# An eight-core transformer block kernel: 2 KB bulk transfers, new engine orders, and a last drive by channel halves

## The edit

Four things. The loads of w_map, w_fc and w_proj read tensors that the host lays out as pieces of 512 floats, 2 KB, per partition, instead of one run of 16 or 8 KB. In `answer_state`, the flag that starts a bank's accumulation is set on even steps only, so `own` of an even step may stand behind `qs` of the next. All four order lists are new; of TensorE's the region around the first steps is shown. The last window's drive goes by channel halves, the second into the state's bank, and its spikes, sum and store follow by halves.

```diff
@@ PE_ORDER, the region of steps 0 to 3
-    k1 1@2, v1 1@0, beta 1@1, k_tok 0@4, v_tok 0@3, q0 0@1, yb 2@2, yl 2, k_tok 1@4, q1 1@0, gram 1@1, v0 1@3, score 0@1,
-    q0 1@4, beta 2@2, k0 2@3, v1 2@2, qn 0@1, q1 2@0, v_tok 1@3, q0 2@1, k1 2@4, yb 3@2, solve 0, score 1@4, own 0, add 0,
-    h 3@0, v0 2@3, qn 1@0, qs 1, ks 1, yl 3, map 0@4, solve 1, v0 3@3, v1 3@1, add 1, own 1, beta 3@0, k1 3@2, ks 2, qs 2,
+    k1 1@2, v1 1@0, beta 1@1, k_tok 0@4, v_tok 0@3, q0 0@1, q0 1@2, q1 1@4, v0 1@0, yb 2@3, k_tok 1@1, gram 1@0, yl 2,
+    yb 3@0, k0 2@3, qn 0@4, score 0@1, k1 2@2, v_tok 1@4, beta 2@3, q1 2@1, q0 2@2, score 1@3, solve 0, h 3@1, v1 2@3,
+    add 0, qn 1@1, own 0, qs 1, ks 1, yl 3, v0 2@1, solve 1, k1 3@3, k0 3@0, add 1, beta 3@2, own 1, v0 3@4, qs 2, ks 2,
...
-            sp.dma_start(map_w, w_map).then_inc(map_loaded, 16)
+            sp.dma_start(region[:, :].rearrange("p (j x) -> p j x", x=PIECE), w_map.rearrange("j p x -> p j x")).then_inc(map_loaded, 16)
             sp.dma_start(maskT[:, :, :], mask_map).then_inc(map_loaded, 16)
             sp.dma_start(WoT[:, :, :], w_o).then_inc(late_loaded, 16)
-            sp.dma_start(WfcT[:, :, :], w_fc).then_inc(late_loaded, 16)
-            sp.dma_start(WprojT[:, :, :], w_proj).then_inc(late_loaded, 16)
-            for g in range(NW):
+            sp.dma_start(WfcT[:, :, :].rearrange("p k f -> p (k f)").rearrange("p (j x) -> p j x", x=PIECE), w_fc.rearrange("j p x -> p j x")).then_inc(late_loaded, 16)
+            sp.dma_start(WprojT[:, :, :].rearrange("p f c -> p (f c)").rearrange("p (j x) -> p j x", x=PIECE), w_proj.rearrange("j p x -> p j x")).then_inc(late_loaded, 16)
+            for g in range(NW - 1):
                 sp.wait_ge(out_ready, g + 1)
                 sp.dma_start(out[g].rearrange("p a b t -> p (a b t)"), out_sb[:, g % 2, :]).then_inc(out_stored[g % 2], 16)
+            for a in range(CB):
+                sp.wait_ge(out_ready, NW + a)
+                sp.dma_start(out[NW - 1, :, a, :, :].rearrange("p b t -> p (b t)"), out_sb[:, (NW - 1) % 2, a * P:(a + 1) * P]
+                             ).then_inc(out_stored[(NW - 1) % 2], 16)
             for r in range(2):
-                sp.wait_ge(out_stored[r], 16 * (NW // 2))
+                sp.wait_ge(out_stored[r], 16 * (NW // 2 + r * (CB - 1)))
...
+            def count_spikes(spikes_of, g, here):
+                count = counts[:, g % 2, here]
+                n = tick(dve.tensor_scalar(count, spikes_of, edges[0], None, ALU.is_gt))
+                for e in edges[1:]:
+                    after(n)
+                    n = tick(dve.scalar_tensor_tensor(out=count, in0=spikes_of, scalar=e, in1=count,
+                                                      op0=ALU.is_gt, op1=ALU.add))
+                after(n)
+                return count.rearrange("p (x t) -> p x t", t=WIN)
+
             def spikes(g):
-                if g == NW - 1:
-                    wait_full(dve, ("drive", g))
-                    spikes_of = ring_bank(("drive", g))[:, 0:C]
-                else:
-                    evicted(dve, ("drive", g))
-                    spikes_of = drive[:, g % 2, :]
-                count = counts[:, g % 2, :]
+                evicted(dve, ("drive", g))
                 if g >= 2:
                     dve.wait_ge(out_ready, g - 1)
-                a = tick(dve.tensor_scalar(count, spikes_of, edges[0], None, ALU.is_gt))
-                for e in edges[1:]:
-                    after(a)
-                    a = tick(dve.scalar_tensor_tensor(out=count, in0=spikes_of, scalar=e, in1=count,
-                                                      op0=ALU.is_gt, op1=ALU.add))
-                after(a)
+                count = count_spikes(drive[:, g % 2, :], g, slice(0, C))
                 if g >= 2:
                     dve.wait_ge(out_stored[g % 2], 16 * (g // 2))
                 dve.scalar_tensor_tensor(
-                    out=out_sb[:, g % 2, :].rearrange("p (x t) -> p x t", t=WIN), in0=count.rearrange("p (x t) -> p x t", t=WIN),
-                    scalar=1.0 / NUM_STEPS, in1=window(g).rearrange("p a b t -> p (a b) t"),
-                    op0=ALU.mult, op1=ALU.add).then_inc(out_ready, 1)
+                    out=out_sb[:, g % 2, :].rearrange("p (x t) -> p x t", t=WIN), in0=count, scalar=1.0 / NUM_STEPS,
+                    in1=window(g).rearrange("p a b t -> p (a b) t"), op0=ALU.mult, op1=ALU.add).then_inc(out_ready, 1)
+
+            def last_spikes(a):
+                g = NW - 1
+                here = slice(a * P, (a + 1) * P)
+                if a == 0:
+                    dve.wait_ge(out_ready, g - 1)
+                    wait_full(dve, ("drive", g))
+                    count = count_spikes(ring_bank(("drive", g))[:, 0:P], g, here)
+                    dve.wait_ge(out_stored[g % 2], 16 * (g // 2))
+                else:
+                    dve.wait_ge(last_full, 1)
+                    count = count_spikes(banks[:, STATE, 0:P], g, here)
+                dve.scalar_tensor_tensor(
+                    out=out_sb[:, g % 2, here].rearrange("p (x t) -> p x t", t=WIN), in0=count, scalar=1.0 / NUM_STEPS,
+                    in1=window(g)[:, a, :, :], op0=ALU.mult, op1=ALU.add).then_inc(out_ready, 1)
...
-                                         state[:, s % 2, a * B + b, :], start=(a == 0), stop=False, skip_group_check=True)
+                                         state[:, s % 2, a * B + b, :], start=(a == 0 and s % 2 == 0), stop=False, skip_group_check=True)
...
-                for f in range(j * per, (j + 1) * per):
+                if g < NW - 1:
+                    for f in range(j * per, (j + 1) * per):
+                        for a in range(CB):
+                            last = pe.matmul(dst[:, a * P:(a + 1) * P], WprojT[:, f, a * P:(a + 1) * P], hid[:, g % 2, f, :],
+                                             start=(f == 0 and a == 0), stop=(f == FB - 1), skip_group_check=True)
+                    if j:
+                        filled(name, last)
+                else:
                     for a in range(CB):
-                        last = pe.matmul(dst[:, a * P:(a + 1) * P], WprojT[:, f, a * P:(a + 1) * P], hid[:, g % 2, f, :],
-                                         start=(f == 0 and a == 0), stop=(f == FB - 1), skip_group_check=True)
-                if j:
-                    filled(name, last)
+                        half = dst[:, 0:P] if a == 0 else banks[:, STATE, 0:P]
+                        for f in range(j * per, (j + 1) * per):
+                            last = pe.matmul(half, WprojT[:, f, a * P:(a + 1) * P], hid[:, g % 2, f, :],
+                                             start=(f == 0), stop=(f == FB - 1), skip_group_check=True)
+                        if j and a == 0:
+                            filled(name, last)
+                    if j:
+                        last.then_inc(last_full, 1)
...
+    def in_pieces(w):
+        return w.reshape(P, -1, 512).transpose(1, 0, 2)
+
...
-        "w_map": a["L0_cond2_weight"].reshape(groups, C // rows, rows, C).transpose(0, 2, 1, 3).reshape(P, C // rows, C),
+        "w_map": in_pieces(a["L0_cond2_weight"].reshape(groups, C // rows, rows, C).transpose(0, 2, 1, 3).reshape(P, -1)),
-        "w_fc": split(a["L0_ffn_W_fc"]),
-        "w_proj": split(a["L0_ffn_W_proj"]),
+        "w_fc": in_pieces(split(a["L0_ffn_W_fc"])),
+        "w_proj": in_pieces(split(a["L0_ffn_W_proj"])),
```

More of the change, by code:

```diff
@@ L31 @@
     h 0@0, yb 0@1, yl 0, k0 0@2, k1 0@3, v0 0@4, h 1@0, beta 0@1, q1 0@2, h 2@3, yb 1@0, yl 1, gram 0@1, v1 0@4, k0 1@3,
-    k1 1@2, v1 1@0, beta 1@1, k_tok 0@4, v_tok 0@3, q0 0@1, yb 2@2, yl 2, k_tok 1@4, q1 1@0, gram 1@1, v0 1@3, score 0@1,
-    q0 1@4, beta 2@2, k0 2@3, v1 2@2, qn 0@1, q1 2@0, v_tok 1@3, q0 2@1, k1 2@4, yb 3@2, solve 0, score 1@4, own 0, add 0,
-    h 3@0, v0 2@3, qn 1@0, qs 1, ks 1, yl 3, map 0@4, solve 1, v0 3@3, v1 3@1, add 1, own 1, beta 3@0, k1 3@2, ks 2, qs 2,
-    k0 3@4, solve 2, map 1@0, add 2, own 2, v_tok 2@3, qs 3, ks 3, map 2@1, solve 3, oT 0@0, map 3@1, own 3, k_tok 2@0,
@@ L36 @@
[L36 to L45, removed]
@@ L46 @@
-    driveb 5, z 7@1, driveb 6, fc0 7@3, fc0b 7, fc1 7@4, fc1b 7, drive 7@0, driveb 7"""
-ACT_ORDER = """
[L49 to L58, removed]
@@ new lines @@
+    k1 1@2, v1 1@0, beta 1@1, k_tok 0@4, v_tok 0@3, q0 0@1, q0 1@2, q1 1@4, v0 1@0, yb 2@3, k_tok 1@1, gram 1@0, yl 2,
+    yb 3@0, k0 2@3, qn 0@4, score 0@1, k1 2@2, v_tok 1@4, beta 2@3, q1 2@1, q0 2@2, score 1@3, solve 0, h 3@1, v1 2@3,
+    add 0, qn 1@1, own 0, qs 1, ks 1, yl 3, v0 2@1, solve 1, k1 3@3, k0 3@0, add 1, beta 3@2, own 1, v0 3@4, qs 2, ks 2,
+    v1 3@1, solve 2, v_tok 2@2, map 0@4, add 2, own 2, map 1@1, ks 3, oT 0@4, qs 3, solve 3, map 2@1, own 3, add 3,
+    gram 2@4, map 3@1, score 2@3, k_tok 2@0, qs 4, ks 4, x2 0@4, q0 3@1, solve 4, oT 1@4, v_tok 3@0, x2 1@3, z_tok 0@4,
@@ new lines @@
```

(47 more changed lines are left out.)

## The program it belongs to

```python
y = x @ W_base.T + b_base + 2.0 * einsum('bter,eor,be->bto', x @ As, Bs, cond)     # low-rank experts
q, k, v = (silu(short_conv(y @ W.T, taps)) for W, taps in ...)                    # 4 taps along time
q, k = l2norm(q), l2norm(k)                                                        # per head, 16 heads of 16
beta = sigmoid(y @ Wb.T)
for t in range(256):                                                               # delta rule
    v_new = (v_t - k_t S) * beta_t
    S = S + outer(k_t, v_new)
    o_t = (q_t / 4) S
x = x + rmsnorm_per_head(o) * o_norm_w @ Wo.T
z = x @ w_bot.T + bias        # w_bot[b] = sum_g cond[b, g] * weight[g] * mask
d = relu(z @ W_fc.T) ** 2 @ W_proj.T                                               # 256 -> 1024 -> 256
x = x + spikes(d) / 5         # 5 steps of a leaky threshold unit: five comparisons of d with fixed edges
```

## Where the time went without the edit

| | before |
|---|---|
| median of three runs | 221.86 us (207.49 to 223.32) |
| profiled execution, its own time | 209.33 us |
| its span, slowest core (page) | 206.6 us |
| spans of cores 0 to 7 | 202.6, 201.2, 201.8, 206.6, 199.7, 206.8, 205.0, 201.7 us |
| mean granted clock of cores 0 to 7 | 0.995, 0.994, 0.997, 0.992, 0.994, 0.986, 0.994, 0.999 |
| busy: PE, PEld | 192.8, 164.0 us |
| busy: DVE, ACT, POOL | 117.3, 103.2, 108.2 us |

### One profiled run, no edit

One profiled execution on the slowest core, in us unless ns is written; L12 is line 12 of the kernel. 1 busy time (PEld: TensorE's weight loads), 2 busy tenths in 40 slices (PEclk: granted clock), 3 DMA queues, 4 the chain that ended last, 5 costly groups with the idle time before them and its releaser, 6 DMA issues.

```text
span 206.6 us, 11313 instructions; the slowest of 8 cores (199.7 to 206.8 us)
## 1 busy us (share of the span) xinstructions
PE 192.8 (93%) x5140; PEld 164.0 (79%) x5140; DVE 117.3 (57%) x262; ACT 103.2 (50%) x203; POOL 108.2 (52%) x154
## 2 busy tenths in 40 slices
PE   7779997999899999899999999999999999999990
PEld 2557774777787879687988888889889999898990
DVE  0147793399995756984348643489333736250534
ACT  2049598497969279855517432233532232364240
POOL 8100399889888743998895799875031050000000
PEclk9999996999999999999999999999999999999999
DMA  4699970000000000000000000000000000000010
GB/s 117 170 205 322 330 295 8 5 3 5 3 3 6 3 3 6 3 6 3 3 8 30 3 6 3 3 32 3 29 3 6 29 3 8 29 0 3 0 51 25
DMA packets 3934, 9.18 MB, mean 44 GB/s; under 512 B 688, under 2 KB 2224, under 8 KB 3504
## 3 DMA queue, kind: packets, MB, share of 16 engines
q1 hardware_dynamic: 3312, 7.88, 12.7%
q10 hardware_dynamic: 576, 0.59, 0.9%
HBM read 7.42 MB, written 1.05 MB: 41 GB/s over the span
## 4 chain that ended last, share of the span: by engine, by line
PE 82%; DMA 7%; DVE 6%; issue 2%; SPq 1%; ACT 0%; ACTq 0%
PE banks L1032 15%; PE banks L1044 15%; PE banks L875 8%; PE banks L849 7%; PE banks L971 5%; PE banks L927 5%; DMA xT<-x 4%; PE banks L990 4%; PE banks L1013 4%; PE banks L1002 4%; DVE acc L423 3%; DMA WbaseT<-w_base 3%; PE banks L942 3%; PE banks L910 2%; PE banks L824 2%
## 5 line engine op out<-in xcount | busy, mean ns | idle before, releaser
L423 DVE SCALAR_TENSOR_TENSOR acc<-banks,col,acc 128x256 f32<-128x256 f32 x72 | 34.2, 482 | 9.8 <-ACT acc L628 8.1
L1032 PE MATMUL banks<-zT,WfcT 128*128 128x128 f32 x256 | 32.9, 279 | 0.3 <-issue 0.3
L378 POOL TENSOR_TENSOR o_root<-o_var,cst 128x16 f32<-128x16 f32 x7 | 20.3, 2901 | 24.1 <-DVE o_var L539 12.7
L1044 PE MATMUL banks<-hid,WprojT 128*128 128x128 f32 x256 | 32.2, 279 | 0.0
L1032 PEld LDWEIGHTS banks<-zT,WfcT 128*128 128x128 f32 x256 | 30.1, 192 | 1.1 <-issue 0.4
L1044 PEld LDWEIGHTS banks<-hid,WprojT 128*128 128x128 f32 x256 | 29.7, 192 | 1.0 <-issue 0.4
L849 PE MATMUL banks<-yT,WqkvT 128*128 128x268 f32 x96 | 26.2, 405 | 1.3 <-ACT yT L616 0.9
L772 ACT ACTIVATE hid<-banks 128x512 f32<-128x512 f32 x16 | 9.5, 596 | 27.0 <-PE banks L1032 27.0
L297 POOL TENSOR_TENSOR lower<-lower,low_tmp 128x28 f32<-128x28 f32 (+6 forms) x56 | 20.5, 366 | 4.4
L356 POOL TENSOR_TENSOR length<-key_ss,cst 128x32 f32<-128x32 f32 x4 | 21.7, 5424 | 0.1
L295 POOL TENSOR_TENSOR low_tmp<-lower 128x28 f32<-128x28 f32 (+6 forms) x56 | 19.1, 342 | 4.2
(11 more groups left out here) (99 smaller groups left out, 326.4 us busy)
## 6 DMA issues: line engine op xcount, KB each, us to landing
region<-w_map SPq DMA_DIRECT2D x1, 2048.0 KB, 13.6
xT<-x SPq DMA_DIRECT2D x4, 256.0 KB, 7.1
WfcT<-w_fc SPq DMA_DIRECT2D x1, 1024.0 KB, 16.6
WprojT<-w_proj SPq DMA_DIRECT2D x1, 1024.0 KB, 19.2
out<-out_sb SPq DMA_DIRECT2D x8, 128.0 KB, 1.7
WqkvT<-w_qkv SPq DMA_DIRECT2D x3, 256.0 KB, 6.1
WbaseT<-w_base ACTq DMA_DIRECT2D x1, 256.0 KB, 6.2
maskT<-mask_map SPq DMA_DIRECT2D x1, 256.0 KB, 14.7
```

Of the source, the lines that this page charges most:

```text
L378: pool.tensor_tensor(o_root[:, w % 2, :], o_var[:, w % 2, :], const["neg_half"].broadcast_to([P, 2 * PAIRS]), ALU.pow).then_inc(root_ready ...
L423: ins = dve.scalar_tensor_tensor(out=part, in0=src[:, :, k:k + CHUNK], scalar=taps[:, n, a, k:k + 1], in1=part, op0=ALU.mult, op1=ALU.add)
L1032: last = pe.matmul(dst[:, f * P:(f + 1) * P], WfcT[:, k, at:at + P], zT[:, g % 2, k * P:(k + 1) * P], start=(k == 0), stop=(k == CB - 1), ...
L1044: last = pe.matmul(dst[:, a * P:(a + 1) * P], WprojT[:, f, a * P:(a + 1) * P], hid[:, g % 2, f, :], start=(f == 0 and a == 0), stop=(f == ...
```

## On the chip

Change in run time: +3.4%.

The changed kernel took 215.7 us (median of six runs, 213.9 to 224.7) where the kernel before took 209.4 (median of six, 207.5 to 223.3). The ratio is 1.034, with a 95% interval of 1.028 to 1.040.

A forecast was written before the change was run, and what follows sets the result against it. TensorE was taken to bound the kernel, busy 192.8 of 206.6 us. The sum was 207.5 - 4.1 - 0.3 = 203.1, set at 203.5 us for a chance that part of the hole stays; range 200 to 218 us.

The forecast's parts named there:

- TensorE's idle stretch of 2.36 us at 31 us: Slowest core, amid eight projections: 2 KB loads let instructions slip in, removing the 2.36 us hole and some 1.7 us slow clock.
- The new orders are worth 0.3 us: All engines' step orders: they add no matmul and TensorE has few waits left to hide, so a gain of 0.3 us.
- The last window's drive, spikes and store by channel halves: Kernel's end: first half ready 0.9 us early, but twelve vector operations replace six; tail ends 2.7 us behind, as before.
- The strongest way to the other side: Fetch stays starved by 2 KB transfers, a new order opens a wait: one to three us added, 210 us; slower 0.06.

## Afterwards

### Why the prediction was wrong

The forecast was 203.5 us, 2% faster counted from 207.5, with 0.06 for slower by more than 2%. The kernel came out 3.4% slower. The main cause of that is the new orders of the engines' steps: with the old ones put back, and all else of the change kept, the kernel took 1.004 times the time of before (interval 0.999 to 1.009), instead of 1.034.

- **TensorE's idle stretch of 2.36 us at 31 us goes with the 2 KB transfers, and the slow clock behind it: 4.1 us.** This step carried the forecast, and failed. With the three bulk loads in 2 KB pieces alone the kernel took 1.004 (0.999 to 1.008) times the time of before, and the hole's median went from 1.9 to 2.1 us. The hole was rightly read as instructions that arrive late, but not rightly as a queue behind large packets. TensorE's instructions are brought in blocks of 256 by transfers of 16 KB. The hole stands at instruction 699, where such a block begins, and the block's transfer began 2.9 to 3.0 us (median of the cores) after TensorE entered the block before, with either packet size. That cores 1 and 4 of before had small holes (0.5 us) was no evidence for the packets. What makes some early transfers start late was not found.
- **The new orders are worth 0.3 us, as TensorE has few waits left to hide.** This step failed too, and by more than the first. It counted what an order could take away and not what it could add. TensorE was nearly always busy, so any new stop was sure to cost. Two came.
- **First stop: VectorE behind GpSimd, about half of the loss.** The new orders put GpSimd's two products of the map with its mask, 2.36 us each, beside two short VectorE operations that stand ahead of the residual that TensorE needs for step 4 of the delta rule. Those took 2.51 and 1.80 us instead of 0.28 and 0.18, and TensorE waited 2.2 to 3.1 us on every core. With the mask products cut to 4 of 256 columns (the rest unmasked) the wait was gone and the ratio 1.017 (1.010 to 1.024) instead of 1.034.
- **Second stop: blocks of instructions that are not there, most of the rest by the trace.** Holes at block starts, where TensorE's next 256 instructions had not arrived, rose from 5.0 to 8.0 us in the mean of the cores. With the mask products cut down they were 8.9, 3.9 us above before, while the mean span was 2.8 us above and the time 1.7%. So the holes can account for what the mask leaves, but the sum does not close to the microsecond. That the place of the block starts can do it was shown: 32 tiny matmuls of 2.0 us in all, which shift the later instructions by half a block, doubled the holes to 15.8 us and took the kernel to 1.085. No run took the holes alone away, so their share is read from the traces. Some of them stand behind quick blocks and some behind transfers that began late, and what makes those late stays open.
- **The slow clock adds to the bill.** It cost 1.3 us in the mean before and 3.8 after; it fell to 1.7 when the wait behind the mask was gone. Behind that wait seven of the eight cores had 3.4 us at a granted clock of 0.50, and none had them there with the mask products cut down. I had priced it for the hole of before and not for new ones.
- **The last window's drive, spikes and store by channel halves bring next to nothing: right.** A half-width operation took 0.29 to 0.32 us (0.3 estimated), and the tail from the last matmul to the last vector operation was 2.95 us against 2.74. The timeline of the kernel after at its end:

```profile
205.17 3.74 PE L1071 MATMUL banks<-hid,WprojT 128*128 128x128 f32 x32
...
208.12 0.29 DVE L575 TENSOR_SCALAR counts<-banks 128x128 f32<-128x128 f32 x1 [3.32 <-PE banks L1071]
208.44 1.27 DVE L578 SCALAR_TENSOR_TENSOR counts<-banks,counts 128x128 f32<-128x128 f32 x4
...
211.57 0.29 DVE L605 SCALAR_TENSOR_TENSOR out_sb<-counts,xT 128x128 f32<-128x128 f32 x1
```

- **The strongest way to the other side** was that the hole stays and a new order opens a wait at the state's chain, at 210 us. Both happened, though the hole did not stay because of the 2 KB transfers, and the new block holes were not in it: 1.034 x 207.5 = 214.6 us. The 0.06 for slower by over 2% was too little: four rewritten orders on a kernel whose bounding engine is 93% busy have more ways to lose than to win.

The range, 200 to 218 us, holds the measured 215.7, but only because its upper end stood for the spread of the times of before.

### What to carry to other kernels

When an order is changed on a kernel whose main engine is nearly always busy, list what each engine runs at the same moment, and look for short VectorE operations on SBUF ahead of a critical one beside GpSimd's wide products of SBUF tensors: they can last as long as their neighbour. Number TensorE's instructions in 256s: a hole with the releaser "issue" that stands on such a boundary on every core that shows it is instruction supply. A stretch of quick matmuls ahead of it can be its cause (under 3.0 us for 256 instructions here); so can a block's transfer that begins late, for which no cause was found here, and the packet size of the bulk loads was not one. Compare two orders only with this in mind, since adding or dropping a few dozen matmuls moves all later boundaries and can be worth more than the order itself.

### What the hardware showed that I had not expected

- 32 tiny matmuls (128 TensorE instructions, 2.0 us) made the kernel 5% slower, 1.085 instead of 1.034, most of it by the place of the later block boundaries: block holes 15.8 us instead of 8.0, slow clock 7.6 instead of 3.8.
- Instructions at a hole ran 2.2 to 3.0 us after their 16 KB transfer began, whether the bulk loads were still landing (at 31 us, transfers' share 0.30) or long done (at 44 us, share 0.02).
- A 128x32 scaling on VectorE took 1.80 us, ten times its 0.18, beside a GpSimd product of two SBUF tensors of 2.36 us, and kept its 0.18 on all cores beside GpSimd's power operation of 5.41 us. Cut into eight, each mask product became 3.5 us instead of 2.36, so shorter pieces had their price.
- Tiny matmuls behind the warm-up ones did not keep the clock: on core 0 the mean granted clock of 10 to 20 us was 0.72, between the levels of 1.2 and 2.4 GHz, where the kernel after without them had 1.00.
